# Norm weights folded into the raw weights on POOL, ScalarE's copies of queries, output and query weights moved, in an eight-core cross-attention, latent attention and experts kernel

## The chip, the cores and the metric

The kernel runs on the eight cores of one Trainium2 chip. Each core works on one sample of the batch, 512 tokens of 512 channels, with all the weights; the cores exchange nothing. The metric is the device time in microseconds of the slowest core, the median of the runs.

## The reference

With `x` and `ctx` of shape (8, 512, 512), the reference computes two gated sublayers in float32:

```
h = layernorm(x)
x = x + tanh(g_xattn) * (softmax(q k^T / sqrt(32)) v @ W_proj + b_proj)   # q = h @ W_q, k, v = ctx @ W_kv, 16 heads of 32
z = layernorm(x)
n1 = w_ln1 * z / rms(z)
q = n1 @ Wq;  latent, k_rope = n1 @ Wkva;  k_nope = v = latent @ Wkvb      # 16 heads, 32 plain and 32 rotated columns
y = z + causal_attention(q, [k_nope, rope(k_rope)], v) @ Wo
n2 = w_ln2 * y / rms(y)
p = softmax(n2 @ Wgate + bias), the two largest kept and normalised to sum 1
x = x + tanh(g_ffn) * (y + shared_expert(n2) + sum_e p_e * expert_e(n2))   # expert: (silu(n2 Wg) * (n2 Wu)) Wd, 8 of them, 256 wide
```

`w_ln1` and `w_ln2` are vectors of 512. They multiply a channel of the normed input, so they can as well multiply the matching row of each weight that this input meets.

## The kernel before

Everything is written by hand as five queues, one for each engine, with semaphores between them. Every product is split for precision: a float32 operand is kept as a "main" part in the fp32r type, which ScalarE (ACT) makes by a copy, and a "rest" (the operand less its main part), which VectorE (DVE) or GpSimd (POOL) makes by a subtraction; TensorE (PE) sums three of the four products. `split_sum` (line 46) is one such sum, of 12 matmuls over 512 channels; its matmuls stand in the profile under line 51.

The stages follow each other on PE. The cross attention (`a`) loads and splits `W_k`, `W_q`, `W_v` and `W_proj`, makes keys, queries (in four groups of four heads, `a_project_q(0)` to `(3)`) and values (in four token tiles, `a_values`), and then attends group by group (`attend`, line 1110). Before the exponentials of a group, the row maxima of its scores are found: `first_maxima` on PE (line 1016) makes scores for one tile of 128 queries, DVE reduces them (`first_of` and `maximum`, lines 695 and 689, reduction on line 692), and after all four tiles `turn_max` (line 1067) turns the maxima so that they can be added to the scores as a last term of the sum. In `attend` each step k of a group makes scores for 128 keys, ACT takes their exponentials (`exps`, line 489, instruction on line 498), and PE weighs the values (`weigh`, line 1074) and sums the weights (`sum_up`, line 1088). A group's result is taken out of PSUM by ACT (`take`), its reciprocal by DVE (line 715), the quotient by POOL (`normalise`, line 321, instruction on line 325), its main part by ACT (`output_main`, line 434), its rest by POOL (`output_rest`, line 316).

Between the steps of ACT stand the copies of the weights that the next stage needs, each at a fixed place in its queue:

- Queries of group 2 and values of tiles 0 to 2 (lines 484 to 488): ACT copies values 0, 1 and 2, then the main part of the expert gate `wgate`, then the queries of group 2. On PE the product of these queries comes ahead of the last `first_maxima` and of `a_values(2)` (lines 1189 to 1192). On DVE `first_of(a, 3)` stands behind `q_rest_of(a, 2)` (lines 755 and 756).
- `b_kva` and `b_kvb`, the latent weights, behind step 1 of group 1 (line 531), and `b_wq`, the query weights of the second attention, in two pieces of 128x2048 behind step 1 of groups 2 and 3 (line 536). POOL makes their rests behind `output_rest` of the group before (`lat_weight_rests`, `bq_rest_of`, line 348).
- `b_wo`, the output weights of the second attention (`b`), in one piece of 128x2048 behind step 1 of its group 0 (line 588).

From `a` to `b`, for each tile t of 128 tokens, `first_norm` (DVE, line 763) adds the projection to `x` and makes its statistics, POOL takes a power (line 353) and makes the normed tile `xn` (line 356), PE transposes it (line 1204) behind some filler matmuls (`keep_clock`, line 985; `LN_KEEP` = 0, 3, 4, 4), ACT copies the transposed tile in four pieces of 128x128, each scaled by its column of `w1`, which holds `w_ln1` (line 544), and DVE makes the rests in four pieces, scaled likewise (`scaled_rests`, line 797). Then PE makes latents, keys, queries and rotated parts from `xT`.

From `b` to the experts the same is done with `w2`: `second_sum`, a square with a sum on ACT (line 603), power and product on POOL (lines 408 and 411), transposes (line 1280), scaled copies (`y_mains`, line 596), scaled rests. Then come the gate's logits and nine experts, the shared one first. Expert n's raw weights are loaded by SP's queue when the ones before have been used (line 263), ACT and DVE make main part and rest (`gu_main_of`, `gu_rest_of`, lines 571 and 842), PE multiplies (`wide`, line 1283, and `down`), and POOL makes the rest of the hidden layer (line 417).

POOL also has the masks of the causal exponentials (`trim`, line 376), the rotated parts (`rope_rest_of`) and the rests of `b_wo` (`wo_rest_of`, line 385).

## Time and profile before

| what | us |
|---|---|
| median of the three runs | 448.22 (447.62, 448.22, 494.12) |
| the profiled execution, its own time | 448.47 |
| span of its slowest core, core 0 | 446.8 |
| spans of the eight cores | 440.0 to 446.8 |
| busy on core 0: PE, DVE, ACT, POOL | 410.7, 233.7, 161.4, 130.9 |

The span runs from the first to the last instruction of a core; the profiled execution's own time is 1.67 us above it. Busy times of engines overlap, so the table tells which engine has least room, and the timeline of each engine tells where even that engine waits. In the rows, a bracket at the end of a line holds the idle time ahead of an instruction and what ended it.

### The profile page before, as it was taken

The numbers are of one execution on the slowest core, as the hardware profiler recorded it, in microseconds if no ns is written. First come the engines' busy times: TensorE is split into PE (matmuls) and PEld (weight loads), VectorE is DVE, ScalarE is ACT, GpSimd is POOL, SyncE is SP. The second block draws the span as 40 slices with busy tenths as digits, with TensorE's granted clock in tenths as the row PEclk, the third lists the DMA queues.
The fourth block names the chain that finished last, engine by engine and source line by source line (L and its number), as shares of the span: only waits on it lengthen the run. The fifth ranks groups of instructions, "written<-read, shape, count | busy, mean of one in ns | idle before, by whom it ended". The sixth has DMA issues, their size and how long they took to land.

```text
span 446.8 us, 7133 instructions; the slowest of 8 cores (440.0 to 446.8 us)
## 1 busy us (share of the span) xinstructions
PE 410.7 (92%) x3030; PEld 283.4 (63%) x3030; DVE 233.7 (52%) x415; ACT 161.4 (36%) x226; POOL 130.9 (29%) x124
## 2 busy tenths in 40 slices
PE   2789879999989598997999998999999999999997
PEld 2567554444346376775464654678888888888885
DVE  0484345597635835653363637786536335435414
ACT  1355114566562324114233543446314314313110
POOL 1239330014462934335145225312202202202201
PEclk9999969999999999999799999999999999999999
DMA  7941020002000000005100000603430331210002
GB/s 159 328 149 61 10 96 0 1 2 95 1 2 0 0 2 0 1 1 179 59 3 1 3 1 1 235 1 131 152 141 13 129 141 41 101 48 0 1 2 94
DMA packets 5600, 26.70 MB, mean 60 GB/s; under 512 B 896, under 2 KB 896, under 8 KB 3648
## 3 DMA queue, kind: packets, MB, share of 16 engines
q1 hardware_dynamic: 5328, 25.97, 17.3%
q8 instruction: 24, 0.39, 0.4%
q0 software_dynamic: 240, 0.27, 0.2%
q14 instruction: 8, 0.07, 0.0%
HBM read 25.19 MB, written 1.05 MB: 59 GB/s over the span
## 4 chain that ended last, share of the span: by engine, by line
PE 78%; DVE 6%; POOL 6%; ACT 4%; issue 3%; DMA 2%; SPq 0%; ACTq 0%; POOLq 0%; DVEq 0%
PE banks L51 45%; PE banks L1001 10%; PE banks L1009 7%; PE banks L1083 5%; PE banks L1096 5%; PE banks L1105 3%; DMA stage<-in_ctx 2%; DVE neg_max L692 2%; POOL prob L356 1%; ACT prob L498 1%; PE banks L1013 1%; POOL arena L302 1%; POOL prob L382 1%; DVE o_norm L715 1%; PE banks L1296 1%
## 5 line engine op out<-in xcount | busy, mean ns | idle before, releaser
L51 PE MATMUL banks<-oT,arena 128*128 128x512 f32 (+1 forms) x456 | 100.1, 378 | 0.1
L692 DVE TENSOR_REDUCE neg_max<-banks 128x1 f32<-128x512 f32 (+3 forms) x128 | 69.0, 585 | 46.0 <-PE banks L1013 30.8
L51 PEld LDWEIGHTS banks<-oT,arena 128*128 128x128 f32 x456 | 82.4, 188 | 16.4 <-issue 0.3
L498 ACT ACTIVATE prob<-banks 128x1024 f32<-128x1024 f32 (+3 forms) x64 | 54.2, 862 | 75.5 <-PE banks L1001 75.3
L1009 PE MATMUL banks<-qk 32*128 32x512 f32 (+2 forms) x384 | 60.8, 402 | 0.2
L417 POOL TENSOR_TENSOR xT<-prob,xT 128x1024 fp32r<-128x1024 f32 x9 | 21.7, 2408 | 123.9 <-ACT xT L628 123.9
L1001 PE MATMUL banks<-qk 32*128 32x512 f32 (+2 forms) x384 | 51.8, 400 | 6.6 <-ACT prob L498 4.0
L1001 PEld LDWEIGHTS banks<-qk 32*128 32x128 f32 x384 | 28.3, 187 | 41.6 <-ACT prob L498 20.7
L51 PE MATMUL banks<-arena,xT 128*128 128x512 f32 x216 | 50.3, 389 | 0.0
L51 PEld LDWEIGHTS banks<-arena,xT 128*128 128x128 f32 x216 | 40.5, 188 | 8.4
L51 PE MATMUL banks<-xT,arena 128*128 128x512 f32 (+1 forms) x180 | 43.3, 394 | 2.4 <-ACT v L432 1.1
L51 PEld LDWEIGHTS banks<-xT,arena 128*128 128x128 f32 x180 | 32.8, 196 | 10.5 <-ACT v L432 1.9
L940 DVE TENSOR_TENSOR prob<-banks,prob 128x1024 f32<-128x1024 f32 x9 | 11.0, 1224 | 52.0 <-PE banks L51 52.0
L1009 PEld LDWEIGHTS banks<-qk 32*128 32x128 f32 x384 | 34.0, 187 | 5.7 <-DVE neg_max L692 3.1
L929 DVE SCALAR_TENSOR_TENSOR x_tok<-banks,sums,x_tok 128x512 f32<-128x512 f32 x32 | 24.0, 751 | 16.2 <-PE banks L51 15.2
L1083 PE MATMUL banks<-prob,v 128*32 128x512 f32 (+3 forms) x256 | 29.6, 535 | 0.4 <-POOL prob L382 0.4
L382 POOL TENSOR_SCALAR_AFFINE_SELECT prob<-prob 128x256 f32<-128x256 f32 x32 | 14.3, 451 | 52.8 <-ACT prob L498 52.7
L1096 PE MATMUL banks<-prob,ones 128*32 128x512 f32 (+3 forms) x256 | 29.0, 525 | 0.9 <-POOL prob L382 0.9
L628 ACT ACTIVATE xT<-prob 128x1024 fp32r<-128x1024 f32 x9 | 9.6, 1062 | 47.8 <-DVE prob L940 47.8
L1105 PE MATMUL banks<-arena,oT 128*128 128x512 f32 x96 | 23.6, 397 | 2.5 <-DVE oT L735 2.5
L715 DVE RECIPROCAL o_norm<-sums 128x128 f32<-128x128 f32 (+1 forms) x18 | 21.8, 1210 | 7.4 <-ACT sums L521 7.4
L1105 PEld LDWEIGHTS banks<-arena,oT 128*128 128x128 f32 x96 | 17.6, 188 | 9.5 <-DVE oT L735 3.3
(160 smaller groups left out, 534.5 us busy)
## 6 DMA issues: line engine op xcount, KB each, us to landing
stage<-in_experts SPq DMA_DIRECT2D x5, 1024.0 KB, 5.8
v<-in_experts SPq DMA_DIRECT2D x4, 1024.0 KB, 5.8
sums<-in_experts SPq DMA_DIRECT2D x5, 512.0 KB, 3.6
stage<-in_Wq SPq DMA_DIRECT2D x2, 1024.0 KB, 6.0
prob<-in_experts SPq DMA_DIRECT2D x4, 512.0 KB, 3.7
stage<-in_ctx SPq DMA_DIRECT2D x2, 512.0 KB, 6.9
prob<-in_W_k SPq DMA_DIRECT2D x2, 512.0 KB, 11.1
x_tok<-in_x SPq DMA_DIRECT2D x1, 1024.0 KB, 13.1
```

The source lines that it names most:

```text
L51: last = pe.matmul(out, stationary(a, k), moving(b, k), start=(n == 0), stop=(n == 3 * len(chunks) - 1))
L382: nc.gpsimd.affine_select(out=tile, in_=tile, compare_op=ALU.is_ge, fill=0.0, base=0, pattern=[[0, 2], [1, P]], channel_multiplier=-1).the ...
L417: nc.gpsimd.tensor_tensor(hT[:, n % 2, 1], hidden, hT[:, n % 2, 0].bitcast(F32), ALU.subtract).then_inc(hid_rest, 1)
L498: nc.scalar.activation(prob[:, k % 2, 2 * p:2 * p + 2, q0:], banks[:, 2 * p:2 * p + 2, at:at + T - q0], ACT.Exp, scale=(D2 if causal else ...
L692: nc.vector.tensor_reduce(neg_max_of[:, h:h + 1, t], bank[at][:, 0:(t + 1) * P if causal else T], AX_X, ALU.max, negate=True).then_inc(s.m ...
L715: last = nc.vector.reciprocal(o_norm[:, at], sum_out[:, at])
L929: nc.vector.scalar_tensor_tensor(out=x_tok[:, t], in0=banks[:, 4 + t, :], scalar=share, in1=x_tok[:, t], op0=ALU.mult, op1=ALU.add).then_i ...
L1001: return pe.matmul(to, *terms[n], start=(n == 0), stop=(n == len(terms) - 1))
L1009: return pe.matmul(to[:, 0:width], *terms[n], start=(n == 0), stop=(n == len(terms) - 1 and not causal), skip_group_check=causal)
L1083: last = pe.matmul(bank[PV_BANK][head(h), first:], v[:, k, c:c + HD], prob[:, place % 2, h, first:], start=(place == 0), stop=(place == TT ...
L1096: last = pe.matmul(bank[SUM_BANK][head(h), first:], ones[:], prob[:, place % 2, h, first:], start=(place == 0), stop=(place == TT - 1), sk ...
L1105: product = pe.matmul(bank[out_bank[t]], oT[:, a_, g, t * P:(t + 1) * P], w[:, b_, g, :], start=(g == 0 and n == 0), stop=(g == G - 1 and ...
```

## The change

Five things are changed.

1. `w_ln1` and `w_ln2` are multiplied into the raw weights, in place, on POOL: `gate_raw` (4 instructions of 128x8), the latent weights (4 of 128x256), each half of the query weights (2 of 128x1024), and gate and up weights of each expert (4 of 128x512). ACT's main copies wait for POOL's semaphore in place of the load's. The expert weights are laid out with gate and up beside each other, so that one instruction covers both.
2. The transposed tiles need no scale any more: one ACT copy and one DVE subtraction of 128x512 take the place of four each.
3. The normed tile `xn` of the first transition is made on DVE (`normed`) and no longer on POOL.
4. ACT's copy of the queries of group 2 stands ahead of the copies of `wgate` and of value tile 2.
5. The query weights' main parts are copied in pieces of 128x1024 behind steps 2 and 3 of groups 2 and 3; the output weights' in pieces of 128x512 behind each step of group 1 of the second attention, where they were one piece in group 0. The rests on POOL wait piece by piece.

```diff
@@ POOL, ahead of the rest of wgate
+        pool.wait_ge(small_in, 6 * 16)
+        pool.wait_ge(gate_in, 16)
+        for k in range(KC):
+            last = nc.gpsimd.tensor_scalar(gate_raw[:, k], gate_raw[:, k], w2[:, k:k + 1], 1.0, ALU.mult, ALU.mult)
+        last.then_inc(gate_scaled, 1)
@@ POOL, new
+        def scale_latent():
+            pool.wait_ge(raw_in[0], 16)
+            for k in range(KC):
+                last = nc.gpsimd.tensor_scalar(kva_raw[:, k], kva_raw[:, k], w1[:, k:k + 1], 1.0, ALU.mult, ALU.mult)
+            last.then_inc(w_scaled, 1)
+        def scale_queries(m):
+            pool.wait_ge(raw_in[m + 1], 16)
+            for k in range(2):
+                part = bq_raw[m][:, k * 2 * C:(k + 1) * 2 * C]
+                last = nc.gpsimd.tensor_scalar(part, part, w1[:, 2 * m + k:2 * m + k + 1], 1.0, ALU.mult, ALU.mult)
+            last.then_inc(w_scaled, 1)
+        def scale_gate_up(n):
+            pool.wait_ge(gu_in[n % 2], 16 * (n // 2 + 1))
+            for k in range(KC):
+                part = gu_raw[n % 2][:, k * 2 * I:(k + 1) * 2 * I]
+                last = nc.gpsimd.tensor_scalar(part, part, w2[:, k:k + 1], 1.0, ALU.mult, ALU.mult)
+            last.then_inc(gu_scaled, 1)
         def bq_rest_of(m):
-            pool.wait_ge(bq_main, m + 1)
             for k in range(2):
+                pool.wait_ge(bq_main, 2 * m + k + 1)
@@ POOL, groups of attention a
         for g in range(G):
+            if g == 1:
+                scale_latent()
+            elif g > 1:
+                scale_queries(g - 2)
             if g:
                 normalise(a, g - 1)
                 output_rest(a, g - 1)
@@ POOL, first transition
                                     ALU.pow).then_inc(rms_ready, 1)
-            pool.wait_ge(rms_ready, t + 1)
-            nc.gpsimd.tensor_scalar(xn[:, t], x_tok[:, t], mv[:, t, 0:1], stat[:, 5, t:t + 1],
-                                    ALU.subtract, ALU.mult).then_inc(h_ready, 1)
@@ POOL, wo_rest_of and groups of attention b
-            pool.wait_ge(wo_main, 1)
+            pool.wait_ge(wo_main, n + 1)
             if g > 1:
                 output_rest(b, g - 2)
+            if g == 2:
+                scale_gate_up(0)
@@ POOL, experts
+        scale_gate_up(1)
         for n in range(STEPS):
+            if n < STEPS - 2:
+                scale_gate_up(n + 2)
             pool.wait_ge(hid_main, n + 1)
@@ ACT, ahead of the first exponentials
-        for t in range(TT - 1):
-            v_copy(a, A_BANK, t)
-        act.wait_ge(gate_in, 16)
+        v_copy(a, A_BANK, 0)
+        v_copy(a, A_BANK, 1)
+        q_main_of(a, A_BANK, 2)
+        act.wait_ge(gate_scaled, 1)
         nc.scalar.activation(wgate[:, 0], gate_raw[:], ACT.Copy).then_inc(wgate_main, 1)
-        q_main_of(a, A_BANK, 2)
+        v_copy(a, A_BANK, 2)
@@ ACT, groups of attention a
-                if k == 1 and g >= 2:
-                    act.wait_ge(raw_in[g - 1], 16)
-                    nc.scalar.activation(b_wq[:, 0, 2 * g - 4:2 * g - 2],
-                                         bq_raw[g - 2].rearrange("p (k c) -> p k c", k=2), ACT.Copy).then_inc(bq_main, 1)
+                if g >= 2 and k >= 2:
+                    bq_main_of(g - 2, k - 2)
@@ ACT, first transition (y_mains likewise with oT and Y_BANK)
-            for k in range(KC):
-                nc.scalar.activation(xT[:, 0, k, t * P:(t + 1) * P], bank[B_TURN_BANK[t]][:, k * P:(k + 1) * P],
-                                     ACT.Copy, scale=w1[:, k:k + 1]).then_inc(h_main, 1)
+            nc.scalar.activation(xT[:, 0, :, t * P:(t + 1) * P], tiles_of(B_TURN_BANK[t]), ACT.Copy).then_inc(h_main, 1)
@@ ACT, gu_main_of and groups of attention b
-            act.wait_ge(gu_in[n % 2], 16 * (n // 2 + 1))
+            act.wait_ge(gu_scaled, n + 1)
-                if k == 1 and g == 0:
+                if g == 1:
                     act.wait_ge(wo_in, 16)
-                    nc.scalar.activation(b_wo[:, 0], wo_raw, ACT.Copy).then_inc(wo_main, 1)
+                    nc.scalar.activation(b_wo[:, 0, k], wo_raw[:, k], ACT.Copy).then_inc(wo_main, 1)
@@ DVE, first transition
+        def normed(t):
+            dve.wait_ge(rms_ready, t + 1)
+            nc.vector.tensor_scalar(xn[:, t], x_tok[:, t], mv[:, t, 0:1], stat[:, 5, t:t + 1],
+                                    ALU.subtract, ALU.mult).then_inc(h_ready, 1)
         first_norm(0)
         last_rest(a, 2)
         last_reciprocal(a, 3)
+        normed(0)
         first_norm(1)
         last_rest(a, 3)
+        normed(1)
         first_norm(2)
         first_norm(3)
+        normed(2)
+        normed(3)
@@ DVE, rests of the turned tiles
-            for k in range(KC):
-                nc.vector.scalar_tensor_tensor(out=dst[:, 1, k, at], in0=bank[banks_of[t]][:, k * P:(k + 1) * P],
-                                               scalar=w[:, k:k + 1], in1=dst[:, 0, k, at].bitcast(F32), op0=ALU.mult,
-                                               op1=ALU.subtract).then_inc(rest, 1)
+            nc.vector.tensor_tensor(dst[:, 1, :, at], tiles_of(banks_of[t]), dst[:, 0, :, at].bitcast(F32),
+                                    ALU.subtract).then_inc(rest, 1)
```

`bq_main_of(m, k)` waits for `w_scaled` to reach m + 2 and copies one piece of 128x1024. `tiles_of(n)` is bank n seen as four pieces of 128 columns. PE's waits and its addresses in the expert weights follow the new counts and the new layout; its matmuls stay.

## Rows read from the trace of the kernel before

**Rows 1.** The page, busy us of each engine on core 0, share and instructions

```profile
PE 410.7 (92%) x3030; PEld 283.4 (63%) x3030; DVE 233.7 (52%) x415; ACT 161.4 (36%) x226; POOL 130.9 (29%) x124
```

**Rows 2.** Timeline of PE, 46 to 66 us: start, length, engine, line, instruction, idle before

```profile
46.89 3.01 PE L51 MATMUL banks<-xT,arena 128*128 128x512 f32 x12
...
50.73 3.01 PE L51 MATMUL banks<-arena,ctxT 128*128 128x512 f32 x12
58.16 0.48 PE L1072 MATMUL banks<-ident,neg_max 128*128 128x128 f32 x1 [4.41 <-DVE neg_max L692]
...
60.65 4.87 PE L51 MATMUL banks<-xT,arena 128*128 128x512 f32 x12
```

**Rows 3.** Timelines of ACT and of DVE, 53 to 58 us

```profile
53.79 0.60 ACT L432 ACTIVATE v<-banks 128x512 f32<-128x512 f32 x1 [7.09 <-PE banks L51]
...
54.40 0.59 ACT L424 ACTIVATE qk<-banks 128x512 fp32r<-128x512 f32 x1
...
55.02 0.69 DVE L649 TENSOR_TENSOR qk<-banks,qk 128x512 fp32r<-128x512 f32 x1 [5.55 <-ACT qk L424]
55.63 2.47 DVE L692 TENSOR_REDUCE neg_max<-banks 128x1 f32<-128x512 f32 x4
```

**Rows 4.** Windows: stretch, length, busy (count) of five engines, granted clock, DMA, GB/s

```profile
60.70:65.60 4.90, 4.90 (x19) 3.62 (x20) 0.85 (x2) 1.07 (x2) 0.00 (x0) 0.60 0.51 199
```

**Rows 5.** Groups by form: busy us, mean ns of one, idle before

```profile
L356 POOL TENSOR_SCALAR prob<-x_tok,mv,stat 128x512 f32<-128x512 f32 x4 | 8.3, 2076 | 0.4
...
L678 DVE TENSOR_SCALAR prob<-x_tok,mv,rstd 128x512 f32<-128x512 f32 x4 | 2.0, 563 | 1.2 <-POOL rstd L296 1.2
...
L304 POOL TENSOR_SCALAR sums<-sums,tgx 128x512 f32<-128x512 f32 x1 | 0.7, 706 | 0.0
```

**Rows 6.** Timelines of POOL and of ACT, group 3 of attention a

```profile
120.56 4.74 POOL L340 TENSOR_TENSOR arena<-stage,arena 128x1024 fp32r<-128x1024 f32 x2
127.93 1.28 POOL L325 TENSOR_TENSOR o_norm<-sums,o_norm 128x512 f32<-128x512 f32 x1 [2.63 <-DVE o_norm L715]
...
129.78 1.89 ACT L536 ACTIVATE arena<-stage 128x2048 fp32r<-128x2048 f32 x1
```

**Rows 7.** Timelines of ACT and PE, core 0, group 0 of attention b to group 1

```profile
207.53 1.91 ACT L588 ACTIVATE arena<-stage 128x2048 fp32r<-128x2048 f32 x1 [0.54 <-DMA stage<-in_Wo]
...
210.20 0.50 PE L1001 MATMUL banks<-qk 32*128 32x512 f32 x2 [1.78 <-ACT prob L498]
...
222.25 0.38 PE L1001 MATMUL banks<-qk 32*128 32x256 f32 x2 [0.42 <-DVE neg_max L692]
```

**Rows 8.** Timeline of PE, core 5, the same two places

```profile
205.65 0.49 PE L1001 MATMUL banks<-qk 32*128 32x512 f32 x2 [1.29 <-ACT prob L498]
...
215.35 0.38 PE L1001 MATMUL banks<-qk 32*128 32x256 f32 x2 [0.42 <-DVE neg_max L692]
```

**Rows 9.** Timelines of DVE, POOL and ACT, core 0, from attention a to b

```profile
146.10 0.74 DVE L766 SCALAR_TENSOR_TENSOR x_tok<-banks,tgx,x_tok 128x512 f32<-128x512 f32 x1
...
154.15 2.08 POOL L356 TENSOR_SCALAR prob<-x_tok,mv,stat 128x512 f32<-128x512 f32 x1
...
156.98 1.14 ACT L544 ACTIVATE xT<-banks,w 128x128 fp32r<-128x128 f32 x4 [1.57 <-PE banks L1204]
...
158.16 1.13 DVE L797 SCALAR_TENSOR_TENSOR xT<-banks,w,xT 128x128 fp32r<-128x128 f32 x4 [1.58 <-ACT xT L544]
```

**Rows 10.** Timeline of ACT, core 0, from attention b to the experts

```profile
288.60 1.12 ACT L596 ACTIVATE oT<-banks,w 128x128 fp32r<-128x128 f32 x4
```

**Rows 11.** Timeline of PE, core 0, group 2 of attention b, first product with values

```profile
246.73 0.43 PE L1083 MATMUL banks<-prob,v 128*32 128x128 f32 x8
```

**Rows 12.** Waits, whole span: who waited for whom, us in total, times, longest

```profile
POOL xT L417 <- ACT xT L628: 123.9, 9, 18.0
...
DVE prob L940 <- PE banks L51: 52.0, 8, 8.5
```

**Rows 13.** Line 842, rests of the expert weights: min/median/max ns, first and last start

```profile
L842 DVE TENSOR_TENSOR arena<-stage,arena x5: 2277/2281/2808, 273.1 to 406.2; 128x2048 fp32r<-128x2048 f32 x5
```

33 lines of the change are left out of this document (19 added, 14 removed).

## The prediction, made before the changed kernel was run

> **What bounds the kernel now.** I read the profile's page first: PE is busy 92% of the span and every other engine at most 52% [rows 1]. So a change on the others pays only where PE waits for them, or where a wait has cost PE its clock. Next come the timeline of PE, for its idle brackets, the timelines of ACT, DVE and POOL around each, and the windows with the granted clock. Four places stand out. First, PE idles 4.41 us ahead of the turned maxima, and the projection behind it takes 4.87 us where the same 12 matmuls take 3.01 [rows 2]; in that stretch the granted clock is 0.60, so most of it runs at the lower level, 1.2 GHz in place of 2.4 [rows 4]. Second, the 1.89 us copy of query weights stands between two exponentials [rows 6]. Third, the copy of the output weights waits 0.54 us for its load and runs 1.91 us, and PE idles 1.78 us [rows 7]. Fourth, the passage from `a` to `b` goes through POOL tile by tile [rows 9]. In the experts POOL waits 123.9 us over nine steps and DVE 52.0 us over eight [rows 12]: PE has no wait there that this change touches.
>
> All sums are made against the profiled execution, 448.47 us, whose slowest core is core 0 with 446.8. It lies 0.25 above the median 448.22, within the noise, so I use its sum as it stands.
>
> **Queries of group 2 ahead of value tile 2.** The query product ends at 46.89 + 3.01 = 49.90, but its copy stands behind the copy of value tile 2, which ACT starts at 53.79 after 7.09 us of idling; then come query copy 0.59, rest 0.69, four reductions 2.47, and PE's turn at 58.16 [rows 2, 3]. Ahead of the value copy, the query copy runs from 49.9 to 50.5, the rest to 51.2, the reductions to 53.65. PE is busy with maxima and values until 50.73 + 3.01 = 53.74 [rows 2], so it turns at 53.75: the whole 4.41 us goes, and what is late next is nothing, by 0.1 us. Value copy 2 still starts when its product is there. The copy of the gate stands ahead of it, behind four POOL multiplications of 128x8; each costs at most the 0.71 of 128x512 [rows 5], 2.8 in all, while PE is in the query product and its maxima, and POOL has nothing else. Without the idle time I see no cause for the clock to fall. The projection then takes 3.01 instead of 4.87, 1.86 less. The stretch from 58.16 to 60.65 ahead of it, 2.49 at the lower clock, could lose 1.25; DVE's 0.69 in it (the row of maxima, priced as the rest [rows 3]) doesn't shrink, so I take 1.0. Together 4.4 + 1.9 + 1.0 = **-7.3**. Bounds: -4.4 if the clock falls all the same, -7.5.
>
> **Query weights in two pieces, later.** In group 3 the exponentials of step 2 are ready when the 1.89 us copy starts at 129.78 and wait for it [rows 6]. Gone from there, they start at 129.8. The first piece, half as long (0.95 to 1.05), then lies between them and those of step 3, while PE makes the scores of step 3, which take longer; the second lies behind the last exponentials, while DVE makes a reciprocal. PE's own work takes a little of the gain back: **-1.6** (bounds 0, if PE is the later one, and -1.8). In group 2 the pieces fall into gaps of ACT, as the whole did.
>
> **Output weights in four pieces, later.** Without the copy, the exponentials behind it start as soon as the rotated part before it is copied, some 207.0, and are long enough ahead of PE, which is busy until 208.4 (210.20 less 1.78). I leave 0.2 of the 1.78 [rows 7]: -1.6. The clock is the second part. From the end of this stall to the first stall of group 1, core 0 takes 222.25 - 210.20 = 12.05 us [rows 7], core 5 after a stall of only 1.29 takes 215.35 - 205.65 = 9.70 [rows 8]. The work is the same, so 2.35 us is what core 0 loses to the lower clock after its longer stall. A stall of 0.2 should leave the clock up: -2.35. Together **-3.9**; bounds -1.6 and -4.0. The pieces, a quarter of 1.91 each (some 0.6 with the fixed part), stand in group 1 behind the exponentials of each step, in idle time of ACT, but the first runs into the next exponentials: **+0.1** (0 to 0.4). POOL's rests wait for them piece by piece; masks queue behind the rest of a piece, some 1 us later than now, and PE meets a step's probabilities only after the scores of the next. No load hangs on either moved copy: SP waits for the rests of `W_proj` and of the latent weights, which come no later, and the buffer of the raw output weights is next written in group 3.
>
> **From a to b.** POOL's tile costs 2.08 [rows 9], DVE's same form 0.56 [rows 5]. DVE's queue is now the longer chain. Its second `first_norm` starts at 146.10 [rows 9]; the normed tile 0 goes ahead of it, so 146.6. One `first_norm` occupies 1.8 (a tile's sum, statistics and their small steps). Statistics of tile 1 at 148.4, POOL's power 0.6, tile 1 at 149.2 to 149.7; tiles 2 and 3 have their statistics at 151.5 and 153.3, normed 2 ends at 153.8, normed 3, behind a power, at 154.6. Then 0.4 for the variance step and the rests, of which three can run before the last transposes and copy are done: 155.05 + 4 x 0.62 = 157.6 for the last (0.69 each, overlapping by 0.07 [rows 3]). ACT's copy of a tile is 0.60 [rows 3] for 1.14 [rows 9] and is not last. PE has the first half of the latents from 156.35, 12 matmuls of 256 columns, until 158.0. Now the last rest ends at 158.16 + 1.13 = 159.29 [rows 9], and PE starts the second half there. Gain **-1.2**. If DVE's product costs 0.8 instead of 0.5, three of them count, and 0.4 is left; if the strided whole-tile copy and rest cost as much as the four pieces (1.13), the rests end at 159.6, a loss of 0.3. Bounds +0.3 and -1.3; I take the contiguous forms' prices, which are nearest in size and engine.
>
> **From b to the experts.** POOL still makes the tile. The copy of tile 0, 1.12 [rows 10], stands ahead of the square of tile 3; at 0.60 it frees 0.5, of which POOL's own sequence lets 0.3 through: **-0.3** (0 to -0.5).
>
> **The multiplications.** The form, one column as scalar and the constant 1.0, is that of line 304: 0.71 for 128x512 on POOL; line 356 with two columns takes 2.08 [rows 5]. The trace has no multiplication of a weight, so these are the bounds, and I take 0.65 to 0.7 by form. Latents: 1.4 in a long idle stretch. Queries, first half: 2.7, idle too. Queries, second half: behind the rests that end at 120.56 + 4.74 = 125.30, ahead of the quotient that starts at 127.93 [rows 6]: 2.63 of cover for 2.7, cost 0.1, taken within the 1.6 above. Expert 0: 2.7 ahead of the first masks of group 2. Its start is the end of `output_rest`, some 243.1, the masks are done at 246.5, and PE needs them at 246.73 [rows 11]: 0. Expert 1: 2.8 behind the last normed tile, ahead of ACT's copy of its weights, which fits before the logits are summed: 0. Experts 2 to 8: 2.8 each in POOL's idle time of 123.9 / 9 = 13.8 per step [rows 12]: 0. Their weights are multiplied more than half a step ahead of ACT's copy.
>
> The Trainium skill, in "GPSIMD Engine Reference", section "Engine selection", says that operations with one input run at about line rate on POOL and those with two at half the rate of DVE. Line 304 agrees (0.71), line 356, with one input too, doesn't (2.08) [rows 5]; by the Trainium skill all multiplications stay hidden, by line 356 they would not, which is the rival on the slow side. The Trainium skill, in "Advanced Engine Details and Errata", section "VectorE Performance Modes", says that GpSimd and VectorE's two-port forms block each other at a shared SBUF port, which speaks against multiplying beside DVE's work.
>
> One rest of expert weights took 2.81 where the median is 2.28 [rows 13], so such a rest can be stretched by 0.53 at least. If it waited out all of POOL's 2.8, DVE's idle time of 52.0 / 8 = 6.5 per step [rows 12] would still hold it. Only at the start of the experts is DVE's chain close to PE's.
>
> **Sum.** -7.3 - 1.6 - 3.9 + 0.1 - 1.2 - 0.3 = -14.2; 448.47 - 14.2 = **434.3 us**.
>
> **Rivals.**
> - The clock falls elsewhere. In the new passage DVE normalises tile 1 at 149.7 and tile 2 only at 153.8; after its fillers PE would idle some 1.5 us, and 2.5 before it. If the fall comes there, it runs into the latents, at the price of core 0's, 2.35: 436.7. If instead the clock stays low after the turned maxima, 2.9 of the first term is gone: 437.2; with both 439.5. For: stalls of 1.78 were enough once. Against: one of 1.29 was not.
> - POOL and DVE meet at the start of the experts: four sums and a rest on DVE run beside eight multiplications. Up to 2 us on the chain to the first hidden layer: 436.3.
> - The change doesn't close the first gap, because the turn waits for something that I don't see: the 7.3 becomes 0 and the rest holds: 441.6.
> - The multiplications are dear, 2.08 for 128x512. Then a half of the queries costs 8.3 against 2.63 of cover (+5.7), expert 0 8.3 against 2.9 (+5.4), expert 1 8.3 against 4.8 before ACT's copies of weights and logits are late (+3.5): 14.6, and the gain is gone. It decides from 2.05 per instruction. Each stall of that size would also cost the clock, at 2.35 for one or two of them: 448.9 + 3.5 = 452, slower. For it speaks only line 356.
>
> **Chances.** Forecast 0.62; clock elsewhere 0.20; meeting of POOL and DVE 0.07; gap not closed 0.08; multiplications dear 0.03. The likeliest case alone spans 432 to 436. The range, with the clock's cases and most of the gap not closed outside it, is 431 to 440. Faster by over 2% means under 439.3, about what a measurement of this kernel can tell from no change; the first three cases lie there but for a corner of the second: 0.87. Within 2%: 0.11, the gap not closed and that corner. Slower by over 2%: 0.02, most of the dear case's tail.
>
> **What would show it.** In the new profile PE's turned maxima follow the values without an idle bracket, and the projection behind takes 3.0 us at granted clock 1.00. The exponentials of step 2, group 3, start right behind the main part of group 2's output. No idle time over 0.3 us stands ahead of step 3 in group 0 of `b`, and the stretch to group 1 takes 9.7 us. POOL's multiplications of 128x512 take 0.7. The second half of the latents starts 1 to 1.3 us sooner after the last scores of `a`. The experts take the same time. The prediction is wrong if one of the first two terms is under half of its size, if PE's clock falls in the latents, or if an instruction of PE waits for a mask behind a multiplication.

## The result and the profile after

The changed kernel takes 433.44 us (median of 4; 433.2 to 433.49), the kernel before 447.92 (446.61 to 494.12, 4 runs): ratio 0.9687, 95% interval 0.9662 to 0.9711. Run again as experiment 9 the ratio is 0.9686 (0.9654 to 0.9719). The forecast was 434.3. Executions in which one die as a whole was clocked down (494.12 is one, and three of the five of the first experiment are) are left out of the ratios and of the times given for that experiment.

The page of the changed kernel, slowest core 7, engines and granted clock in 40 slices (9 is 90% or more):

```profile
PE 404.4 (94%) x3030; PEld 280.8 (65%) x3030; DVE 236.3 (55%) x395; ACT 157.9 (37%) x207; POOL 174.8 (40%) x168
...
PEclk9999999999999999999999999999999999999999
```

PE is still the bound, with 6.3 us less busy time for the same matmuls (404.4 for 410.7): the granted clock of this core is 0.9 or more in every slice; POOL has 44 us more [rows 1]. The timeline of PE, core 7, the place of [rows 2] (a bracket is the idle time ahead and what ended it):

```profile
46.79 3.01 PE L51 MATMUL banks<-xT,arena 128*128 128x512 f32 x12
...
50.63 3.02 PE L51 MATMUL banks<-arena,ctxT 128*128 128x512 f32 x12
53.60 0.33 PE L1116 MATMUL banks<-ident,neg_max 128*128 128x128 f32 x1
...
55.65 3.03 PE L51 MATMUL banks<-xT,arena 128*128 128x512 f32 x12
```

The turn has no bracket, and the projection takes 3.03. ACT and DVE in the same place, answering to [rows 3], and the windows answering to [rows 4]:

```profile
49.83 0.60 ACT L460 ACTIVATE qk<-banks 128x512 fp32r<-128x512 f32 x1 [3.24 <-PE banks L51]
...
53.69 0.60 ACT L468 ACTIVATE v<-banks 128x512 f32<-128x512 f32 x1 [3.14 <-PE banks L51]
...
50.46 0.69 DVE L685 TENSOR_TENSOR qk<-banks,qk 128x512 fp32r<-128x512 f32 x1 [1.10 <-ACT qk L460]
51.07 2.48 DVE L728 TENSOR_REDUCE neg_max<-banks 128x1 f32<-128x512 f32 x4
```

```profile
55.60:58.60 3.00, 3.00 (x15) 2.17 (x12) 0.85 (x2) 1.03 (x1) 1.65 (x4) 1.00 0.72 218
```

The queries' copy starts at 49.83 and value copy 2 still as soon as its product is there. The reductions end at 53.55, PE's values at 53.65. The granted clock is 1.00, the upper level, 2.4 GHz.

In group 3 of `a`, the timelines of ACT and POOL [rows 6]:

```profile
122.93 1.92 ACT L535 ACTIVATE prob<-banks 128x1024 f32<-128x1024 f32 x2
124.73 1.06 ACT L550 ACTIVATE arena<-stage 128x1024 fp32r<-128x1024 f32 x1
125.93 1.94 ACT L535 ACTIVATE prob<-banks 128x1024 f32<-128x1024 f32 x2
...
118.43 2.21 POOL L350 TENSOR_SCALAR stage<-stage,w 128x1024 f32<-128x1024 f32 x2
121.08 1.28 POOL L332 TENSOR_TENSOR o_norm<-sums,o_norm 128x512 f32<-128x512 f32 x1 [0.44 <-DVE o_norm L751]
```

The copy of the second half of the query weights stands between exponentials in two pieces of 1.06; the multiplication ahead of the quotient takes 2.21 and leaves 0.44 of its cover. Of the passage to `b`, DVE and PE [rows 9]:

```profile
137.49 0.54 DVE L816 TENSOR_SCALAR prob<-x_tok,mv,stat 128x512 f32<-128x512 f32 x1
...
145.52 0.55 DVE L816 TENSOR_SCALAR prob<-x_tok,mv,stat 128x512 f32<-128x512 f32 x1 [0.44 <-POOL stat L387]
145.98 0.16 DVE L836 TENSOR_SCALAR stat<-mv 128x4 f32<-128x4 f32 x1
146.05 2.47 DVE L842 TENSOR_TENSOR xT<-banks,xT 128x512 fp32r<-128x512 f32 x4
...
140.07 0.97 PE L1149 MATMUL banks<-arena,oT 128*128 128x512 f32 x3 [2.50 <-DVE oT L771]
...
145.14 0.66 PE L1248 MATMUL banks<-ident,prob 128*128 128x128 f32 x4 [1.60 <-DVE prob L816]
...
147.48 11.30 PE L51 MATMUL banks<-xT,arena 128*128 128x256 f32 x60 [0.33 <-DVE xT L842]
```

The latents' 60 matmuls start 0.33 behind PE's last turn, once the first rests are there, and run as one. In the kernel before, the first 12 took 1.67 from 156.70, and the other 48 waited for the last rest (PE, core 0):

```profile
159.34 9.88 PE L51 MATMUL banks<-xT,arena 128*128 128x256 f32 x48 [0.96 <-DVE xT L797]
```

The stalls ahead of the latents lowered the clock on one core of eight, core 4, in these two windows (us, then busy times, the granted clock third from the end):

```profile
142.00:144.00 2.00, 1.99 (x7) 1.13 (x5) 1.83 (x6) 0.60 (x1) 0.75 (x2) 0.55 0.00 0
144.00:146.00 2.00, 2.00 (x12) 1.56 (x12) 1.62 (x4) 0.60 (x1) 1.26 (x2) 1.00 0.00 0
```

PE's slower work there only fills what on the other cores is the second stall, and the clock is back ahead of the latents: core 4's passage is as long as the others'. The next stall of PE in `b`, and the multiplication ahead of the masks [rows 7, 8, 11]:

```profile
207.84 0.38 PE L1045 MATMUL banks<-qk 32*128 32x256 f32 x2 [0.42 <-DVE neg_max L728]
...
228.68 2.70 POOL L358 TENSOR_SCALAR stage<-stage,w 128x512 f32<-128x512 f32 x4
231.33 0.77 POOL L413 TENSOR_SCALAR_AFFINE_SELECT prob<-prob 128x256 f32<-128x256 f32 x2
```

No idle bracket of PE from 185 to 207 us is longer than 0.23. At the start of the experts, POOL, DVE and ACT:

```profile
277.19 2.69 POOL L358 TENSOR_SCALAR v<-v,w 128x512 f32<-128x512 f32 x4
279.86 6.54 POOL L358 TENSOR_SCALAR stage<-stage,w 128x512 f32<-128x512 f32 x4
...
279.20 4.51 DVE L928 SCALAR_TENSOR_TENSOR x_tok<-stage,tgf,x_tok 128x512 f32<-128x512 f32 x4
...
279.91 1.92 ACT L609 ACTIVATE arena<-v 128x2048 fp32r<-128x2048 f32 x1 [1.35 <-POOL v L358]
```

Four multiplications take 2.69 by themselves and 6.54 beside DVE's sums, which take 4.51 in place of 2.73. The groups by form, answering to [rows 5, 13], and POOL's waits in the experts [rows 12]:

```profile
L358 POOL TENSOR_SCALAR stage<-stage,w 128x512 f32<-128x512 f32 x20 | 26.6, 1350 | 0.0
...
L886 DVE TENSOR_TENSOR arena<-stage,arena 128x2048 fp32r<-128x2048 f32 x5 | 13.1, 2615 | 2.9 <-ACT arena L609 2.9
```

```profile
POOL xT L453 <- ACT xT L664: 79.7, 9, 13.9
```

POOL waits 44 us less, which went into multiplying, and DVE's rests of expert weights are stretched to 2.62 on the mean; DVE still waits 49.2 for PE, where it waited 52.0.

**The stretches.** To find where the time went, twelve marks were read from each core's timelines, and the stretch between neighbours is the difference of their starts. A range is over the eight cores. The last mark is the end of DVE's last sum. "Changed" holds on all eight cores of both of its profiles to 0.1 or so.

| from, to | before | changed | gain |
|---|---|---|---|
| query product 2, PE's turn | 11.27 | 6.82 | 4.45 |
| turn, projection | 2.49 | 2.05 | 0.44 |
| projection, next scores | 4.0 to 5.0 (core 0: 4.80) | 2.95 | 1.85 |
| to the first reciprocal of the last group of `a` | 72.24 | 70.44 | 1.80 |
| to ACT's copy of the latents | 23.38 | 21.58 | 1.80 |
| to the first stall of 0.42 in group 1 of `b` | 58.3 to 61.6 (core 0: 61.18) | 57.21 | 3.97 |
| to the first reciprocal of the last group of `b` | 56.22 | 56.23 | 0 |
| to the copy of the logits | 20.18 | 19.54 | 0.64 |
| to the first hidden layer | 8.93 | 8.93 | 0 |
| to the last hidden layer | 125.11 | 125.09 | 0 |
| to the end | 11.63 | 11.63 | 0 |

The gains on the slowest cores, 0 before and 7 after, add up to 14.95, and the profiled executions differ by 448.47 - 433.46 = 15.01.

### The profile page after: what moved, and what is told of

Read it like the earlier page. It is cut to its first block, busy times and chain, and to the rows that moved or that the text cites. A ratio compares the mean times of both kernels' runs of the same rounds, so it can differ in the third digit from the quotient of the medians.

```text
span 431.7 us, 7139 instructions; the slowest of 8 cores (429.0 to 431.7 us)
## 1 busy us (share of the span) xinstructions
PE 404.4 (94%) x3030; PEld 280.8 (65%) x3030; DVE 236.3 (55%) x395; ACT 157.9 (37%) x207; POOL 174.8 (40%) x168
## 4 chain that ended last, share of the span: by engine, by line
PE 82%; DVE 6%; POOL 4%; issue 3%; ACT 2%; DMA 2%; SPq 0%; DVEq 0%; POOLq 0%; ACTq 0%
PE banks L51 46%; PE banks L1045 11%; PE banks L1053 7%; PE banks L1140 5%; PE banks L1127 5%; PE banks L1149 4%; DMA stage<-in_ctx 2%; PE banks L1057 1%; POOL arena L304 1%; ACT prob L535 1%; POOL prob L413 1%; DVE neg_max L728 1%; PE banks L1340 1%; DVE st L805 1%; DVE x_tok L802 1%
## 5 line engine op out<-in xcount | busy, mean ns | idle before, releaser
L1053 PE MATMUL banks<-qk 32*128 32x512 f32 (+2 forms) x384 | 60.3, 395 | 0.2
L1045 PE MATMUL banks<-qk 32*128 32x512 f32 (+2 forms) x384 | 50.4, 392 | 3.5 <-DVE neg_max L728 1.7
L1045 PEld LDWEIGHTS banks<-qk 32*128 32x128 f32 x384 | 27.6, 183 | 37.2 <-issue 20.1
L51 PE MATMUL banks<-xT,arena 128*128 128x512 f32 (+1 forms) x180 | 41.1, 382 | 1.8 <-ACT v L468 1.1
L984 DVE TENSOR_TENSOR prob<-banks,prob 128x1024 f32<-128x1024 f32 x9 | 11.0, 1224 | 49.2 <-PE banks L51 49.2
L1053 PEld LDWEIGHTS banks<-qk 32*128 32x128 f32 x384 | 33.5, 183 | 6.1 <-DVE neg_max L728 3.6
L51 PEld LDWEIGHTS banks<-xT,arena 128*128 128x128 f32 x180 | 31.4, 188 | 9.1 <-ACT v L468 1.9
L358 POOL TENSOR_SCALAR stage<-stage,w 128x512 f32<-128x512 f32 x20 | 26.6, 1350 | 0.0
```

What stands on the lines that cost most here:

```text
L51: last = pe.matmul(out, stationary(a, k), moving(b, k), start=(n == 0), stop=(n == 3 * len(chunks) - 1))
L358: last = nc.gpsimd.tensor_scalar(part, part, w2[:, k:k + 1], 1.0, ALU.mult, ALU.mult)
L1045: return pe.matmul(to, *terms[n], start=(n == 0), stop=(n == len(terms) - 1))
L1053: return pe.matmul(to[:, 0:width], *terms[n], start=(n == 0), stop=(n == len(terms) - 1 and not causal), skip_group_check=causal)
```

## The experiments

Experiments 1 to 4 and 9 to 12 ran on one chip, called A here (the kernel before beside them: 447.05 and 446.62), 5 to 8 on another, B (448.95). Which chip the two kernels of the result ran on isn't on record. Where not said otherwise the edit is to the changed kernel.

**1. Queries back.** ACT's copy of the queries of group 2 stands behind the value copy again.

```diff
-        q_main_of(a, A_BANK, 2)
+        v_copy(a, A_BANK, 2)
         act.wait_ge(gate_scaled, 1)
         nc.scalar.activation(wgate[:, 0], gate_raw[:], ACT.Copy).then_inc(wgate_main, 1)
-        v_copy(a, A_BANK, 2)
+        q_main_of(a, A_BANK, 2)
```

> The changed kernel with the copy of the queries of group 2 put back behind the copies of value tile 2 and of the gate; all else as changed. Theory (two prices: the idle time itself, and the lower clock behind it): the 4.4 us idle time ahead of the turned maxima is back (from the start of the query product to the turn 11.3 us in place of 6.8), and the stretch from the turn to the scores behind the next projection takes 6.5 to 7.3 us in place of 5.0, at a granted clock of about 0.6; in all 6.0 to 6.9 more, so 433.4 + 6.5 = 440 us. Rival (later stages take some of the delay back, so the term is worth less as a whole than where it arises): under 438.

Measured: 439.05 and 439.4, 6.4 above the 432.82 of the changed kernel on this chip. The first three stretches are those of before, 11.27, 2.49 and 4.0 to 4.6, which is 6.0 to 6.6 more; all others are those of the changed kernel. PE, core 0:

```profile
55.83 0.48 PE L1116 MATMUL banks<-ident,neg_max 128*128 128x128 f32 x1 [4.41 <-DVE neg_max L728]
...
58.32 4.65 PE L51 MATMUL banks<-xT,arena 128*128 128x512 f32 x12
```

So the order of ACT's queue alone makes the first term.

**2. Queries back, filled.** As 1, but PE runs 16 matmuls of no use in the idle time, so the wait stays and only the idleness goes. They keep to a free bank, and their results go nowhere.

```diff
         a_values(2)
+        pe.wait_ge(a.q_rest, 2)
+        keep_clock(bank[3], 16)
         turn_max(a, 0)
```

> As the kernel with the queries' copy put back, but TensorE runs 16 filler matmuls of 512 columns (16 x 0.246 = 3.9 us) between the value product and the turned maxima, where it would idle 4.4. Theory of the two prices: the turn comes no earlier (11.3 us from the query product), but the clock stays at its upper level, so the stretch from the turn to the next scores takes 5.0 us as in the changed kernel; 433.4 + 4.5 = 437.9 us. Rival (the lower clock in that stretch has another cause than the idle time, for example the loads that run then): the stretch takes 6.5 to 7.3 us all the same, 440 us.

Measured: 438.52, ratio 0.9806 (0.9762 to 0.9851). The turn is as late as in 1 (11.27), the stretch behind it is 2.05, and the projection takes 2.95 on cores 1 and 4 to 7. On cores 0, 2 and 3 it takes 4.5 though PE had idled only 0.79 and 0.40. PE and the window of the projection, core 0:

```profile
52.30 3.79 PE L1032 MATMUL banks<-arena 128*128 128x512 f32 x16
56.87 0.33 PE L1116 MATMUL banks<-ident,neg_max 128*128 128x128 f32 x1 [0.79 <-DVE neg_max L728]
...
58.49 0.49 PE L1045 MATMUL banks<-max_row,ones_row 4*128 4x512 f32 x2 [0.40 <-DVE max_row L740]
...
58.92 4.62 PE L51 MATMUL banks<-xT,arena 128*128 128x512 f32 x12
```

```profile
58.90:63.50 4.60, 4.60 (x19) 3.34 (x16) 0.82 (x2) 1.02 (x1) 1.02 (x3) 0.63 0.65 233
```

All eight cores have these two rests. So on five cores the lost clock goes with the 4.41 of idle time; on three, rests shorter than the 1.29 of [rows 8] were enough for it, or something else is, which stays open. The rival's loads alone are not it: from 58.9 to 62 us the DMA engines are busy for 0.43 to 0.73 of the time on the five cores and for 0.63 to 0.83 on the three.

**3. Queries alone.** The kernel before with only the copy of the queries put ahead.

```diff
-        for t in range(TT - 1):
-            v_copy(a, A_BANK, t)
+        v_copy(a, A_BANK, 0)
+        v_copy(a, A_BANK, 1)
+        q_main_of(a, A_BANK, 2)
+        v_copy(a, A_BANK, 2)
         act.wait_ge(gate_in, 16)
         nc.scalar.activation(wgate[:, 0], gate_raw[:], ACT.Copy).then_inc(wgate_main, 1)
-        q_main_of(a, A_BANK, 2)
```

> The kernel before with one edit only: the copy of the queries of group 2 ahead of the copies of value tile 2 and of the gate. No norm weight is folded and nothing else is moved. Theory: the term stands by itself, -6.0 to -6.9 us, so 447.9 - 6.6 = 441.3 us, with 6.8 us from the query product to the turn and 5.0 from there to the next scores. Rival (it needs the other parts, as the waits behind it take the gain): 445 or more.

Measured: 441.42, ratio 0.9868 (0.9823 to 0.9913), 5.6 under before. The first three stretches are wholly those of the changed kernel. On cores 0, 3 and 7 the fourth is 73.7 in place of 72.2: the clock now falls behind the copy of the query weights. PE has the same stalls on all cores, 1.03 and 0.41; the windows of core 0 and of core 1:

```profile
124.00:128.00 4.00, 3.59 (x28) 1.33 (x32) 0.00 (x0) 2.66 (x3) 3.65 (x2) 0.74 0.00 0
```

```profile
124.00:128.00 4.00, 3.58 (x36) 1.32 (x40) 0.00 (x0) 2.68 (x3) 3.69 (x2) 1.00 0.00 0
```

Part of the first gain is given back by a later stall on some cores, and the slowest core sets the time. The kernel before has the same two stalls (1.03 and 0.41 on core 0), and there, as in experiment 7, the fourth stretch is 72.2 on every core: why the clock falls behind them only in some kernels and on some cores wasn't found.

**4. Output weights back.** One copy in group 0 of `b`.

```diff
-            pool.wait_ge(wo_main, n + 1)
+            pool.wait_ge(wo_main, 1)
...
-                if g == 1:
+                if k == 1 and g == 0:
                     act.wait_ge(wo_in, 16)
-                    nc.scalar.activation(b_wo[:, 0, k], wo_raw[:, k], ACT.Copy).then_inc(wo_main, 1)
+                    nc.scalar.activation(b_wo[:, 0], wo_raw, ACT.Copy).then_inc(wo_main, 1)
```

> The changed kernel with the output weights copied in one piece of 128x2048 behind step 1 of group 0 of the second attention, as before; all else as changed. Theory of the two prices: a stall of TensorE of 1.3 to 3.1 us ahead of step 3 of group 0, longest where the load of the weights lands last, and on the cores whose stall is longest also 1.1 to 2.4 us from the lower clock; the stretch from the latents' copy to group 1 grows from 57.2 to between 58.3 and 61.6 us, and the slowest core's time to 436 to 438 us. Rival (the stall alone counts, the clock's part is a coincidence of core 0): 434.5 to 436, with every core's stretch longer by its stall alone.

Measured: 438.01, ratio 0.9774 (0.9724 to 0.9825), 5.2 above the changed kernel. Only the sixth stretch differs: 58.3 to 63.7 for 57.2. Core 3 (ACT and PE, then the window), and core 0 (PE):

```profile
197.00 1.91 ACT L626 ACTIVATE arena<-stage 128x2048 fp32r<-128x2048 f32 x1 [2.05 <-DMA stage<-in_Wo]
...
199.66 0.79 PE L1045 MATMUL banks<-qk 32*128 32x512 f32 x2 [3.26 <-ACT prob L535]
...
212.72 0.38 PE L1045 MATMUL banks<-qk 32*128 32x256 f32 x2 [0.42 <-DVE neg_max L728]
```

```profile
199.60:209.00 9.40, 9.34 (x72) 5.09 (x72) 1.97 (x4) 2.63 (x4) 1.22 (x3) 0.53 0.37 146
```

```profile
197.09 0.49 PE L1045 MATMUL banks<-qk 32*128 32x512 f32 x2 [1.57 <-ACT prob L535]
...
206.79 0.38 PE L1045 MATMUL banks<-qk 32*128 32x256 f32 x2 [0.42 <-DVE neg_max L728]
```

After 1.57 core 0 takes 9.70 to the next stall, as core 5 did in the kernel before [rows 8]; after 3.26 core 3 takes 13.06 at a mean clock of 0.53, almost all at the lower level, 1.2 GHz. Both parts of the term, stall and clock, are there. Everything ahead is some 10 us earlier than in the kernel before, and on core 3 the copy waits 2.05 for its load in place of 0.54 [rows 7]. The 5.2 is more than the 3.97 that the term was against the kernel before, but the two times were not measured side by side, and this one's ratio leaves some 2 us to each side; that the move is worth more inside the change isn't shown.

**5. Query weights back.** One piece behind step 1, on chip B.

```diff
-                if g >= 2 and k >= 2:
-                    bq_main_of(g - 2, k - 2)
+                if g >= 2 and k == 1:
+                    act.wait_ge(w_scaled, g)
+                    nc.scalar.activation(b_wq[:, 0, 2 * g - 4:2 * g - 2],
+                                         bq_raw[g - 2].rearrange("p (k c) -> p k c", k=2), ACT.Copy).then_inc(bq_main, 1)
```

> The changed kernel with the query weights of the second attention copied whole (128x2048) behind step 1 of groups 2 and 3, as before; all else as changed. Theory: TensorE's stall of 1.03 + 0.41 us in group 3 is back and the stretch from the scores behind the last query projection to the end of attention a takes 72.2 us in place of 70.4 on every core, +1.8; where the clock falls behind that stall, as it did on three of eight cores with the queries moved alone, 73.7. The slowest of eight cores pays: 435.2 to 436.8 us. Rival (the gain there came from something else that changed, the latent weights' multiplication or the quotient): 433.4 to 434.0, stretch 70.4.

Measured: 440.08, ratio 0.9778 (0.9728 to 0.9829). The fourth stretch is 72.2 on six cores, 1.8 longer, and 73.7 on two, as in experiment 3. The total can't be set against 432.8: here the stretch from the first to the last hidden layer was 127 to 130.5 and not 125.1, on which more below.

**6. Thrice.** Each expert's weights are multiplied by a column of ones twice more ahead of the true product, eight instructions of 128x512 added to four, so that a set costs what [rows 5] would make of two columns. The values stay the same.

```diff
+            for r in range(2):
+                for k in range(KC):
+                    part = gu_raw[n % 2][:, k * 2 * I:(k + 1) * 2 * I]
+                    last = nc.gpsimd.tensor_scalar(part, part, ones[:, 0:1], 1.0, ALU.mult, ALU.mult)
+                last.then_inc(again, 1)
+                pool.wait_ge(again, 2 * n + r + 1)
```

> The changed kernel with two more multiplications by one on POOL ahead of each of the four multiplications by the norm weight of every expert's gate and up weights, so 12 instructions of 128x512 for each expert in place of 4 (8.1 us in place of 2.7 by their undisturbed time, the price of the rival in which the multiplications are dear). Theory of cover, by undisturbed times: masks of group 2 of attention b come 4.6 us late (+4 to +5 there), ScalarE's copies at the start of the experts 3.6 us late (+3 to +4), and in each later step POOL has 8.1 + 2.4 us of work in 16.3, so nothing: 433.4 + 8 = 441 to 443 us. Rival (POOL and VectorE block each other, as the four multiplications of 6.54 us in the changed kernel suggest): by the mean of 1.25 us for one POOL needs 15 + 2.4 us of each step of 16.3, so the steps themselves grow by 0.5 to 2 us each, seven times: 447 to 457 us.

Measured: 451.89, ratio 1.0044 (1.0015 to 1.0074). The seventh stretch is 63.4 for 56.2, the eighth 24.8 for 19.5, the ninth 10.8 for 8.9: 14.4 together. POOL and PE, core 4:

```profile
227.85 5.49 POOL L360 TENSOR_SCALAR stage<-stage,ones 128x512 f32<-128x512 f32 x8
...
236.07 1.12 POOL L420 TENSOR_SCALAR_AFFINE_SELECT prob<-prob 128x256 f32<-128x256 f32 x3
...
236.89 0.65 PE L1134 MATMUL banks<-prob,v 128*32 128x128 f32 x8 [5.33 <-POOL prob L420]
```

PE waits 5.33 for a mask behind the weights of expert 0, and 1.9 more goes with the clock (0.50 on every core from 236 to 240 us). For expert 1 the prediction's dear rival was too cheap: 5.3 and 1.9 where it had 3.5; eight multiplications take 7.10 beside DVE's sums there and 5.49 by themselves. So the multiplications are free only while they are small, and the cover ends where the rows put it. In experts 2 to 8 PE has no idle bracket, but the tenth stretch is 126.9 to 130.7, and on cores 6 and 7 it is 130.4 and 130.0 where experiments 5, 7 and 8 have 126.3 to 127.2. The mean granted clock from 320 to 420 us is 0.93 to 0.96 on all cores; in experiments 5 and 8 it is 1.00 on all but cores 4 and 5, which have 0.96. So here the experts do cost something, by the clock and not by a wait.

**7. Folding alone.** Multiplications and whole-tile copies and rests; queries, both weights' copies and the normed tiles as before.

```diff
-        q_main_of(a, A_BANK, 2)
+        v_copy(a, A_BANK, 2)
...
-                if g >= 2 and k >= 2:
-                    bq_main_of(g - 2, k - 2)
+                if g >= 2 and k == 1:
...
-                if g == 1:
+                if k == 1 and g == 0:
...
-        normed(0)
...
-        normed(1)
...
-        normed(2)
-        normed(3)
```

> The changed kernel with all four orders put back (copies of queries, query weights and output weights as before, the normed tile on POOL): what is left of the change is the folding of the norm weights and the whole-tile copies and rests. Theory: from the end of attention a to the latents' copy 1.0 us less than before (0.54 on ScalarE, 0.44 on VectorE for the last tile), from attention b to the logits' copy 0.6 less, nothing elsewhere: 447.0 - 1.6 = 445.4 us. Rival (the multiplications in POOL's queue delay what is behind them where the orders are the old ones): as the kernel before or slower, 447 to 450.

Measured: 448.61 (10 runs), ratio 1.0004 (0.9983 to 1.0026). The fifth stretch is 22.41 for 23.38 and the eighth 19.53 for 20.18, 1.6 together, as expected. But the tenth is 127.2. Window, core 0, with PE busy throughout:

```profile
308.00:320.00 12.00, 12.00 (x48) 9.97 (x47) 6.30 (x5) 4.97 (x5) 6.79 (x6) 0.83 0.58 208
```

The clock falls in a stretch in which PE never rests, and not to the lower level: from 310 to 324 us it is 0.81 throughout. It does so once on each core here, for 15 to 16 us, and starts between 306 and 310 us on all eight. Either this chip does that to every kernel or the multiplications beside PE bring it on.

**8. Rests between.** The rest of tile 0 of `xT` goes ahead of the last normed tile on DVE, the variance step behind the rests, two fillers fewer.

```diff
-LN_KEEP, Y_KEEP = (0, 3, 4, 4), (0, 3, 2, 2)
+LN_KEEP, Y_KEEP = (0, 3, 4, 2), (0, 3, 2, 2)
...
         last_reciprocal(a, 3)
-        normed(0)
         first_norm(1)
         last_rest(a, 3)
+        normed(0)
         normed(1)
...
         normed(2)
+        turned_rest(xT, B_TURN_BANK, h_main, h_rest, 0)
         normed(3)
-        nc.vector.tensor_scalar(stat[:, 0], mv[:, :, 1], EPS, None, ALU.add).then_inc(var_ready, 1)
...
-        for t in range(TT):
+        for t in range(1, TT):
             turned_rest(xT, B_TURN_BANK, h_main, h_rest, t)
+        nc.vector.tensor_scalar(stat[:, 0], mv[:, :, 1], EPS, None, ALU.add).then_inc(var_ready, 1)
```

> An attempt to beat both kernels in the passage from a to b: the changed kernel with VectorE's normed tile 0 behind the statistics of tile 1 (so that it fills the 0.47 us wait for POOL's power), the first rest of a turned tile between normed tiles 2 and 3 (filling 0.44), the variance step last, and two filler matmuls fewer ahead of the last transposes. Theory: VectorE is the longer chain there, so the stretch from the end of attention a to the latents' copy takes 20.7 us in place of 21.55, and the whole 432.6 us. Rival (TensorE's transposes and projection, not VectorE, hold the stretch; or the clock falls with fewer fillers): 21.5 or more, 433.4 or above.

Measured, on chip B: 436.14, ratio 0.9714 (0.9669 to 0.9758). The fifth stretch is 20.57, as expected, and the experts again 126.3 to 130.2.

**9. The changed kernel again**, on the chip of experiments 1 to 4.

> The changed kernel once more, together with the others of this call. It answers whether the 127.0 to 130.5 us from the first to the last hidden layer, against 125.1 in the changed kernel's own profile, belong to the chip on which the query weights, the folding and the rests were tried or to those kernels. Theory (the chip): here this stretch is the same on this kernel, on the kernel before and on the kernel with the rests between, whatever its length; if it is 125.1 the time is 433.4, if it is 127.2 it is 435.5. Rival (the multiplications of the folding cost the experts 2 us on some executions): this stretch is 127 or more here and 125.1 in the kernel before. The stretches ahead of the experts are those of the changed kernel to 0.1 us either way.

**10. Rests between, again**, beside it.

> The rests of xT between the normed tiles, next to the changed kernel on the same chip. Theory (the passage from a to b is bound by DVE's chain to the last rest): the passage takes 20.6 us for 21.55, nothing behind it gives that back, and the median is 1.0 us under the changed kernel's of this call. Rival (the slowest core is picked by clock losses elsewhere): the passage is as short, but the medians lie within 0.4 of each other.

**11. Normed on POOL.** POOL makes the normed tiles, as before; all else as changed.

```diff
+            pool.wait_ge(rms_ready, t + 1)
+            nc.gpsimd.tensor_scalar(xn[:, t], x_tok[:, t], mv[:, t, 0:1], stat[:, 5, t:t + 1],
+                                    ALU.subtract, ALU.mult).then_inc(h_ready, 1)
...
-        normed(0)
...
-        normed(1)
...
-        normed(2)
-        normed(3)
```

> The normed tiles of b's inputs on POOL as before, all else as in the changed kernel. Theory: POOL's 2.08 us per tile make its queue the longer one again, and the passage takes 22.4 us for 21.55, as in the kernel with the folding alone: 0.85 us over the changed kernel's median of this call. PE then stalls for over 1 us ahead of the latents, so on some cores its clock falls there, at no cost, since the passage is bound by POOL. Rival (the gain of the passage is the strided copies' alone, and who makes the tile does not matter): 21.6, and no difference.

**12. The kernel before against itself.**

> The kernel before against itself, on the chip of this call: what the measurement makes of no change at all, and its stretch from the first to the last hidden layer on this chip. Expected: a ratio of 1.000 with an interval of 0.003 to each side. Theory (the chip): the stretch is that of the changed kernel in this call. Rival (the folding): it is 125.1 where the changed kernel has 127 or more.

Measured beside each other:

| kernel | median | ratio, 95% | fifth stretch | tenth stretch |
|---|---|---|---|---|
| changed again | 432.82 | 0.9686 (0.9654 to 0.9719) | 21.57 | 125.1 |
| rests between, again | 432.22 | 0.9664 (0.9631 to 0.9697) | 20.57 | 125.1 |
| normed on POOL | 433.57 | 0.9695 (0.9661 to 0.9729) | 22.41 | 125.1 |
| before again | 446.9 | 1.0001 (0.9981 to 1.0022) | 23.39 | 125.1 |

The multiplications alone don't lower the clock in the experts: on chip A all four kernels have 125.1 on every core. The 2 us belong to chip B, or to the two together; the kernel before was profiled on A but, as far as is on record, not on B. For the chip speaks that the kernel before, too, took 2.3 us more there. For the two together speak three things: folding alone showed none of its 1.6 (a ratio of 0.9964, outside its interval); the rests between are 14.4 under the kernel before on A and 12.8 on B, though the intervals of the two ratios overlap; and with three times the multiplications the clock fell more often. It stays open.

The passage from `a` to `b` follows the theory at both ends. POOL, in the kernel with normed tiles on POOL, core 2, and DVE in the one with the rests between, core 4:

```profile
144.52 0.56 POOL L387 TENSOR_TENSOR stat<-stat,mhalf 128x1 f32<-128x1 f32 x1
145.18 2.08 POOL L390 TENSOR_SCALAR prob<-x_tok,mv,stat 128x512 f32<-128x512 f32 x1
```

```profile
143.62 0.54 DVE L816 TENSOR_SCALAR prob<-x_tok,mv,stat 128x512 f32<-128x512 f32 x1
144.08 0.68 DVE L823 TENSOR_TENSOR xT<-banks,xT 128x512 fp32r<-128x512 f32 x1
144.68 0.54 DVE L816 TENSOR_SCALAR prob<-x_tok,mv,stat 128x512 f32<-128x512 f32 x1
```

With POOL, 2.7 per tile is the beat (144.52 to 145.18 for the power, then 2.08), and the passage takes 0.84 longer. On core 7 the clock fell in it to a mean of 0.81 from 140 to 147 us, and its passage is no longer than the others'. The median is 0.75 higher, with ranges that overlap (432.89 to 434.06 for 432.67 to 433.24). With the rests between, DVE fills the wait for POOL's power, and the passage takes 1.0 less; the median is 0.6 lower, and its times (431.51 to 432.43) lie below all of the changed kernel's. That version is the fastest measured.

## Why the prediction was right, and where it missed

- **Queries of group 2: -7.3, measured -6.75.** The idle time (4.45 for 4.4) and the projection (1.85 for 1.86) came out; experiment 1 puts all three stretches on the copy's place. The term that was mis-sized is the stretch ahead of the projection: 1.0 taken, 0.44 measured. I halved by the clock all of it but DVE's 0.69. But only PE's own instructions shrink (the turn from 0.48 to 0.33, experiment 1 beside the changed kernel), not the handovers around DVE's row, of which PE still waits 0.40.
- **Query weights in two pieces: -1.6, measured -1.80**, its upper bound. Experiments 3 and 5 show what the forecast lacked: with the first stall gone, the clock falls on two or three cores in eight where the single copy still stands, and costs 1.5. In the kernel before it doesn't fall there, so this is no part of the 1.80, but a loss that the first term alone would have brought.
- **Output weights: -3.8, measured -3.97.** Stall and clock are both borne out by experiment 4, where core 3 pays 13.06 for the 9.70 of core 0. The chance of a first piece in the way of exponentials (+0.1) didn't show.
- **From a to b: -1.2, measured -1.80.** The mechanism held: the whole-tile copies and rests give 0.97 (experiment 7), DVE's normed tiles 0.84 (experiment 11), and reordering DVE's queue moves the stretch again (8 and 10). The size didn't. DVE's step for the variances took 0.07 of its queue, from 145.98 to 146.05, where I charged 0.4. On the old scale, 8.64 later, PE starts the latents at 156.12 where I had 156.35, and since the rests now come in time, its 60 matmuls are one run of 11.30. I counted only how much sooner the second half starts, 158.0 for 159.29, and left out that the two parts of before (1.67 and 9.88) take 0.25 more than one run: that seam is 0.25 and the earlier start 0.23 of the 0.6, the rest is mostly my rounding down to 1.2.
- **From b to the experts: -0.3, measured -0.64.** POOL's queue let through what I gave it: its power for tile 3 starts 5.05 behind that of tile 0 (275.87 less 270.82, core 7) where it took 5.39 (290.60 less 285.21, core 0), 0.34 less. The step that I left out is behind POOL. PE's first expert sum started 0.74 behind the start of the last transposes (292.73 less 291.99), for it needs the rests of the first two tiles, and DVE's scaled pieces, twelve in 3.18 from 290.43, had eight of them done only at some 292.5. Now it starts 0.41 behind (277.68 less 277.27): the other 0.33, which is the whole-tile rests'.
- **Multiplications: 0, measured 0** in all stretches on chip A; whether they have a part in the 2 us of chip B is open. Alone they took 2.69 to 2.70 for four. That agrees with the Trainium skill's "GPSIMD Engine Reference", "Engine selection", where one input runs at about line rate. The form with two columns, which has one input too, does not: 2.08 again in experiment 11, and experiment 6 shows the price that such a form would have had here.
- **The rivals.** The stalls of 2.5 and 1.5 came, as 2.50 and 1.60. The clock did fall in the new passage, but on one core in eight here and on two in the repeat, and at no cost, as it was back before PE became the bound again. The rival had the place right and the price wrong: 2.35 of it belongs to a stretch that PE bounds. POOL and DVE did meet at the start of the experts: 6.54 for 2.69 and 4.51 for 2.73. It cost nothing, since ACT copies the other expert's weights meanwhile and the stretch to the first hidden layer is 8.93 in both kernels. The Trainium skill, "Advanced Engine Details and Errata", "VectorE Performance Modes", has GpSimd and VectorE's two-port forms block each other at a shared port. Both engines slowing down by these numbers fits that; what they meet at, no trace here shows.
- The errors are +0.55, -0.2, -0.2, -0.6 and -0.3, which partly cancel: 14.2 forecast, 14.95 measured. Two terms, the passage and the experts' start, were out by half of their size or more, and the sum hides it.

## What to carry to other kernels

In an in-order queue, look at what a copy is waiting for and who stands behind it: one copy moved ahead on ACT was worth 6.4 us of the 15, and no engine got less work. Price a stall of PE with what the clock loses behind it, and expect that on some cores only, because the slowest core sets the time. Work put on an idle engine is free up to its cover and costs in full behind it: a set of multiplications cost nothing at 2.7 us and over 5 us at 8.2.

## What the runs showed of the hardware, unexpected

- The clock after a rest of PE is not the same on all cores. After rests of 1.03 and 0.41 it fell on 3 of 8 cores, after 0.79 and 0.40, with PE kept busy before, on 3 of 8; after the 2.50 in the changed kernel on 1 of 8, though that rest is the longest of the three. In the kernel before, 1.03 and 0.41 lowered it on none of 8, in both profiles. What else decides wasn't found.
- On chip B the granted clock fell to 0.81, neither of the two levels 0.50 and 1.00 (1.2 and 2.4 GHz) that it goes between behind PE's rests, for some 15 us with PE busy for all of them, and on neighbouring cores alike (the tenth stretch is 127.2 on cores 0 to 3, 130.2 on 4 and 5, 126.3 on 6 and 7 in experiment 8). On chip A the rests between and the changed kernel kept 1.00 there.
- Where POOL's multiplications and DVE's sums overlap, both slow down, POOL by a factor of 2.4, DVE by 1.65; and the rests of expert weights went from 2.28 [rows 13] to 2.6.
